# Routed experts after attention: bulk loads spread over groups, eight row buffers, table values read in fours, idle matmuls at the end of attention

### What is the reference?

```python
x = x + xattn(layernorm(x), ctx, ctx, Wq, bq, Wo, bo)
x = x + ffn(layernorm(x), wg1, bg1, wg2, bg2, We, be)

def xattn(q, k, v, Wq, bq, Wo, bo):
    qp, kp, vp = (t @ Wq.T + bq for t in (q, k, v))      # split into heads
    attn = softmax(einsum('blhe,bshe->bhls', qp, kp) / sqrt(E))
    return merge(einsum('bhls,bshd->blhd', attn, vp)) @ Wo.T + bo

def ffn(x, wg1, bg1, wg2, bg2, We, be):
    xf = x.reshape(-1, D)
    h = gelu(xf @ wg1 + bg1)
    probs = softmax((h @ wg2 + bg2)[:, :20])
    top_vals, top_idx = top_k(probs, 2)
    return sum over the two experts e of: top_val * (xf @ We[e] + be[e])
```

### What does the change do?

- Token tiles, expert weights and zeros are no longer issued in one block before the first group, but behind the groups of batches 0, 1 and 2.
- Row buffers go from four to eight; the first loads wait for attention up to its second last group, and not for its end.
- SyncE, VectorE and TensorE read table values four at a time into registers, and not one per tile.
- The ranks of a batch are made by five matmuls over all four token tiles at once, and not by fourteen. For batch 2 they come one unit earlier.
- In the last five units of attention, where no maxima are left to score, TensorE makes a 128x128 matmul of the identity into an unused bank at four places of each unit.
- Batch 3's second half: VectorE adds the projection from PSUM and makes the norm (before: a ScalarE copy, then GpSimd), its steps come at earlier tiles, and the last attention output is moved by ScalarE's queue.

```diff
-    ROWS_IN, ROWS_T, ROWS_OUT, FETCHED = 4, 3, 4, 8
+    ROWS_IN, ROWS_T, ROWS_OUT, FETCHED = 8, 3, 4, 8
...
-    LAST_HIDE, LAST_SCORE, LAST_RANK = ((2, 3), MAXB + 1), ((3, 0), MAXB + 2), ((3, 2), MAXB + 3)
-
-
-    T_ATT, T_PROJ, T_NORM, T_HIDE, T_SCORE, T_EXP, T_RANK = 3, 5, 13, 16, 19, 20, 26
+    LAST_HIDE, LAST_SCORE, LAST_RANK = ((2, 3), MAXB + 1), ((3, 0), MAXB + 2), ((3, 1), MAXB + 2)
+    WARM = MAXB + 3
+    GRIP = 4
+    T_ATT, T_PROJ, T_NORM, T_HIDE, T_SCORE, T_EXP, T_RANK = 3, 4, 9, 11, 14, 15, 21
...
+        def move_attn(eng, b, g):
+            eng.wait_ge(out_ready, NG * b + g + 1)
+            wait(eng, att_turned, 2 * (b - 1))
+            for j in range(GH):
+                eng.dma_start(attn[32 * j:32 * (j + 1), b % 2, g, :],
+                              attn_out[:, g % 2, j].rearrange("p t e -> p (t e)")).then_inc(attn_moved[b % 2][g], 16)
+        def phase(n):
+            return 0 if n < START[1] else 1
+        def looked_up(eng, table, taken, n, most):
+            ph = phase(n)
+            i = n - START[ph]
+            if i % GRIP == 0:
+                many = min(GRIP, TILES[ph] - i)
+                eng.load(taken[:many], table[0:1, ph, i:i + many])
+            return eng.snap(taken[i % GRIP], min_val=0, max_val=most[ph])
...
-        CONSTS = 12
+        CONSTS = 13
...
-            residual(B - 1, 0)
-            residual(B - 1, 1)
...
-            norm(B - 1)
...
             sp.dma_start(be_copy, be).then_inc(small_loaded, 16)
-            for c in range(B):
-                sp.dma_start(total[:, LT * c:LT * (c + 1), :],
-                             x[c].rearrange("(t p) d -> p t d", p=P)).then_inc(x_loaded, 16)
-            sp.wait_ge(consts_ready, CONSTS)
-            for ph in range(2):
-                sp.dma_start(xs[ph][0:PAST[ph]].rearrange("(e r) d -> r e d", e=NX)[0:P],
-                             zeros[:].unsqueeze(1).to_broadcast([P, NX, D])).then_inc(zeroed, 16)
-                sp.dma_start(xs[ph][PAST[ph]:PAST[ph] + P], zeros[:]).then_inc(zeroed, 16)
-            for e in range(NX):
-                sp.dma_start(we_t[:, e], we[e].rearrange("(k p) o -> p k o", p=P)).then_inc(we_loaded, 16)
+            def load_bulk(b, g):
+                if b == 0:
+                    sp.dma_start(total[:, LT * g:LT * (g + 1), :],
+                                 x[g].rearrange("(t p) d -> p t d", p=P)).then_inc(x_loaded, 16)
+                if b == 1:
+                    for e in range(g * NX // NG, (g + 1) * NX // NG):
+                        sp.dma_start(we_t[:, e], we[e].rearrange("(k p) o -> p k o", p=P)).then_inc(we_loaded, 16)
+                if b == 2 and g < 2:
+                    sp.wait_ge(consts_ready, CONSTS)
+                    sp.dma_start(xs[g][0:PAST[g]].rearrange("(e r) d -> r e d", e=NX)[0:P],
+                                 zeros[:].unsqueeze(1).to_broadcast([P, NX, D])).then_inc(zeroed, 16)
+                    sp.dma_start(xs[g][PAST[g]:PAST[g] + P], zeros[:]).then_inc(zeroed, 16)
             for b in range(B):
                 last = b == B - 1
...
                         load_stack(sp, b + 1, g)
+                        load_bulk(b, g)
                     if last and g == NG - 1:
...
                         sp.dma_start(be_rows, be_copy.partition_broadcast(P)).then_inc(be_loaded, 16)
-                    move_attn(b, g)
+                    if not (last and g == NG - 1):
+                        move_attn(sp, b, g)
+            taken = [sp.alloc_register(f"row{i}") for i in range(GRIP)]
             def load_rows(n):
-                ph = 0 if n < START[1] else 1
+                ph = phase(n)
                 wait(sp, rows_turned, n - ROWS_IN + 1)
                 if n == 0:
-                    sp.wait_ge(keyed_done, 5 * UNITS * NG * B)
+                    sp.wait_ge(keyed_done, 5 * UNITS * (NG * B - 2))
                     sp.wait_ge(zeroed, 64)
...
                         sp.wait_ge(scattered[c], 16 * PAIRS_IN)
-                row = sp.value_load(row_tab[0:1, ph, n - START[ph]:n - START[ph] + 1], min_val=0,
-                                    max_val=PAST[ph])
+                row = looked_up(sp, row_tab, taken, n, PAST)
                 sp.dma_start(rows_in[:, n % ROWS_IN, :], xs[ph][bass.ds(row, P), :]).then_inc(rows_loaded[n % ROWS_IN], 16)
             def store_rows(n):
-                ph = 0 if n < START[1] else 1
+                ph = phase(n)
                 sp.wait_ge(made_copied, n + 1)
...
                 sp.dma_start(ys[ph][at:at + P, :], rows_out[:, n % ROWS_OUT, :]).then_inc(made_stored[n % ROWS_OUT], 16)
...
                     copy_att(B - 1, 1, MAXB)
-                if n == T_PROJ:
-                    copy_proj(B - 1, 1, MAXB + 1)
                 if n == T_NORM:
...
                 if n == T_NORM + 1:
...
             normalise(B - 1, NG - 1, MAXB + 2)
+            residual(B - 1, 0, MAXB + 1)
             stats(B - 1, 0)
...
                 add_expert(n)
-                if n == T_PROJ + 1:
+                if n == T_PROJ:
+                    residual(B - 1, 1, MAXB + 1)
                     stats(B - 1, 1)
                     moments(B - 1)
+                if n == T_PROJ + 2:
+                    norm(B - 1)
                 if n == T_SCORE:
...
                 if n == T_EXP + 1:
...
                 last.then_inc(scores_done, 1)
+            def keep_warm():
+                nc.tensor.matmul(psum[:, WARM, 0:P], ident[:], ident[:], start=True, stop=True)
             def turn_max(count):
...
                 nc.tensor.transpose(psum[0:2 * GH * LT, SINGLE, 0:P], max_split[:].rearrange(
...
                 pe.wait_ge(either_ready, c + 1)
+                at = psum[:, bank, 2 * P:2 * P + (LT + 1) * NX].rearrange("p (t x) -> p t x", t=LT + 1)
+                nc.tensor.matmul(at, before[:], either[:], start=True, stop=False, skip_group_check=True)
                 for t in range(LT):
-                    at = psum[:, bank, 2 * P + t * NX:2 * P + (t + 1) * NX]
-                    nc.tensor.matmul(at, before[:], either[:, t, :], start=True, stop=(t == 0))
-                    for s in range(t):
-                        nc.tensor.matmul(at, ones[:], either[:, s, :], start=False, stop=(s == t - 1))
-                for t in range(LT):
-                    last = nc.tensor.matmul(psum[:, bank, 3 * P:3 * P + NX], ones[:], either[:, t, :],
-                                            start=(t == 0), stop=(t == LT - 1))
+                    last = nc.tensor.matmul(at[:, t + 1:], ones[:], either[:, t:t + 1].to_broadcast([P, LT - t, NX]),
+                                            start=False, stop=(t == LT - 1), skip_group_check=True)
                 last.then_inc(rank_done, 1)
             def turn_rows(n):
...
                 last.then_inc(rows_turned, 1)
+            taken = [pe.alloc_register(f"expert{i}") for i in range(GRIP)]
             def expert(n):
-                ph = 0 if n < START[1] else 1
+                ph = phase(n)
                 if n == START[ph]:
                     pe.wait_ge(expert_ready, ph + 1)
-                e = pe.value_load(expert_tab[0:1, ph, n - START[ph]:n - START[ph] + 1], min_val=0, max_val=NX - 1)
+                e = looked_up(pe, expert_tab, taken, n, (NX - 1, NX - 1))
                 pe.wait_ge(rows_copied, n + 1)
...
                 for k in range(KC):
...
                             if not maxima:
+                                if g > 2 or uu > 2:
+                                    keep_warm()
                                 return
...
                             scores((g + ahead) % NG, (FIRST + 4 * (UNITS * g + uu) + i) % ITEMS)
...
-            pe.wait_ge(logits_ready, B - 1)
+            pe.wait_ge(held_added, B - 1)
...
-                    pe.wait_ge(proj_copied, 2 * B - 1)
+                    pe.wait_ge(total_ready, 2 * B - 1)
```

More of the change, by code:

```diff
@@ L559, in attend_and_feed @@
         chosen = sb("chosen", [P, B, TOP_K, LT, NX], F32)
-        either = sb("either", [P, LT, NX], F32)
+        either = sb("either", [P, LT + 1, NX], F32)
         before = sb("before", [P, P], F32)
@@ L705, in _ @@
             nc.gpsimd.memset(zeros[:], 0.0).then_inc(consts_ready, 1)
+            nc.gpsimd.memset(either[:, LT], 0.0).then_inc(consts_ready, 1)
             nc.gpsimd.memset(moved_more[:], float(-2 * PAST[0])).then_inc(consts_ready, 1)
@@ L795, in place_max @@
                                      max_rows[n:n + HP * LT, :]).then_inc(max_placed, 16)
[L797 to L803, removed]
             for g in range(1, NG):
@@ L962, in _ @@
                             copy_att(B - 1, 0, MAXB)
-                        if last and (g, uu) == (3, 3):
-                            copy_proj(B - 1, 0, MAXB + 1)
             copy_out(NG * B)
+            move_attn(act, B - 1, NG - 1)
             for n in range(2):
@@ L1027, in stats, with residual, norm @@
                     nc.vector.bn_stats(stats2[:, t, :], total[:, LT * c + t, :]).then_inc(stats_done, 1)
```

(27 more changed lines are left out.)

### Where does the old version spend its time?

The page is one execution under the profiler, slowest core; times in us unless marked ns, Lnnn a source line. Parts: engine busy times, 40 slices in busy tenths (PEclk is TensorE's granted clock), DMA queues, the critical chain, the costliest instruction groups (busy, mean ns, idle before and its releaser), DMA issues.

```text
span 745.5 us, 10161 instructions
## 1 busy us (share of the span) xinstructions
PE 603.2 (81%) x3149; PEld 299.1 (40%) x3149; DVE 449.8 (60%) x747; ACT 363.3 (49%) x529; POOL 114.0 (15%) x124
## 2 busy tenths in 40 slices
PE   6878468579999999998999989988967787776670
PEld 5666123133333443335433335432425455443340
DVE  3887595558888788786788786861241224323332
ACT  4554004447877777774777875677321231111110
POOL 2000005000000012002221004030040301215314
PEclk9999655879999999997999998998557989799995
DMA  5997999953345422540642451000313333436535
GB/s 169 323 366 244 302 189 354 338 96 62 61 66 87 86 51 41 83 87 25 119 67 49 62 86 58 9 8 26 124 64 106 113 100 120 149 124 200 170 123 183
DMA packets 79205, 94.86 MB, mean 127 GB/s; under 512 B 18468, under 2 KB 62644, under 8 KB 79028
## 3 DMA queue, kind: packets, MB, share of 16 engines
q1 hardware_dynamic: 69748, 79.57, 42.1%
q0 software_dynamic: 3072, 8.39, 3.5%
q10 hardware_dynamic: 6336, 6.29, 2.6%
HBM read 53.71 MB, written 38.03 MB: 123 GB/s over the span
## 4 chain that ended last, share of the span: by engine, by line
PE 42%; ACT 10%; DVE 9%; DMA 9%; SPq 7%; issue 7%; POOL 2%; DVEq 2%; POOLq 0%; ACTq 0%
PE psum L1306 12%; PE psum L1296 10%; ACT probs L940 7%; DVE max_part L992 7%; DMA q_stack<-xs 6%; PE psum L1384 6%; PE psum L1271 4%; PE psum L1325 2%; PE psum L1372 2%; SPq L825 2%; DVEq L1174 2%; SPq L823 1%; PE psum L1285 1%; SPq L853 1%; DVE probs L1175 1%
## 5 line engine op out<-in xcount | busy, mean ns | idle before, releaser
L992 DVE TENSOR_REDUCE max_part<-psum 128x2 f32<-128x1024 f32 x256 | 295.8, 1218 | 79.7 <-PE psum L1271 78.3
L940 ACT ACTIVATE probs<-psum 128x1024 f32<-128x1024 f32 (+1 forms) x320 | 259.5, 852 | 131.2 <-PE psum L1296 124.4
L1296 PE MATMUL psum<-q_stack,k_stack 50*128 50x512 f32 x512 | 153.6, 498 | 30.2 <-DMA q_stack<-max_rows 16.7
L1306 PE MATMUL psum<-probs,v_stack 128*17 128x512 f32 x1024 | 146.6, 648 | 0.0
L1271 PE MATMUL psum<-k_stack,q_stack 48*128 48x512 f32 x512 | 127.6, 471 | 17.4 <-DVE max_part L992 12.9
L1296 PEld LDWEIGHTS psum<-q_stack,k_stack 50*128 50x128 f32 x512 | 63.0, 195 | 176.6 <-ACT probs L940 109.8
L1384 PE MATMUL psum<-we_t,probs 128*128 x280 | 88.8, 446 | 21.3 <-ACT probs L926 16.8
L1175 DVE TENSOR_TENSOR probs<-psum,k_stack 128x256 f32<-128x256 f32 x70 | 29.7, 424 | 118.8 <-PE psum L1384 99.9
L926 ACT ACTIVATE probs<-psum 128x256 f32<-128x256 f32 x70 | 26.8, 383 | 137.0 <-PE psum L1372 137.0
L1271 PEld LDWEIGHTS psum<-k_stack,q_stack 48*128 48x128 f32 x512 | 66.4, 206 | 56.3 <-DVE max_part L992 52.0
L1384 PEld LDWEIGHTS psum<-we_t,probs 128*128 128x128 f32 x280 | 54.1, 215 | 41.8 <-issue 36.2
(11 more groups left out here) (125 smaller groups left out, 406.1 us busy)
## 6 DMA issues: line engine op xcount, KB each, us to landing
k_stack<-k_parts SPq DMA_DIRECT2D x96, 128.0 KB, 4.8
q_stack<-xs SPq DMA_DIRECT2D x70, 128.0 KB, 2.1
ys<-probs SPq DMA_DIRECT2D x70, 128.0 KB, 1.7
k_parts<-stage SPq DMA_DIRECT2D x16, 512.0 KB, 7.6
q_stack<-q_parts SPq DMA_DIRECT2D x96, 64.0 KB, 3.9
xs<-zeros SPq DMA_DIRECT2D x2, 2560.0 KB, 11.0
we_t<-in_L_ffn_We_dram SPq DMA_DIRECT2D x20, 256.0 KB, 6.4
v_parts<-v_stage SPq DMA_DIRECT2D x8, 544.0 KB, 9.0
```

The lines of the kernel that those rows point to most:

```text
L940: nc.scalar.activation(probs[:, uu % 2, at:at + n, :], psum[:, bank:bank + n, :], ACT.Exp, scale=SCALE).then_inc(exp_done, 1)
L992: nc.vector.tensor_reduce(max_part[:, group % 2, 2 * h:2 * h + 2, t, half:half + 1], psum[:, bank:bank + 2, :], AX_X, ALU.max).then_inc(sc ...
L1296: last = nc.tensor.matmul(psum[:, KEYED + m - at if n == 2 else SINGLE, :], k_stack[rows, g, h, st * P:(st + 1) * P], q_stack[rows, g, h, ...
L1306: last = nc.tensor.matmul(psum[32 * j:32 * j + VW, OUTB, :], v_stack[:, g, st, j * VW:(j + 1) * VW], probs[:, uu % 2, GH * s + j, :], star ...
```

### How fast was the old version?

| what | value |
|---|---|
| median of 3 runs | 754.34 us (746.75 to 759.84) |
| the profiled execution | 747.23 us, span 745.5 us |
| TensorE matmuls, VectorE, ScalarE, GpSimd busy | 81%, 60%, 49%, 15% of the span |
| window 180 to 230 us (attention): TensorE busy, granted clock, DMA share | 47.53 us, 1.00, 0.49 |
| window 550 to 565 us (between attention and experts): the same | 6.41 us, 0.61, 0.17 |
| window 640 to 725 us (expert tiles): the same | 59.98 us, 0.92, 0.49 |
| chain of waits, 554.16 to 557.24 us | SyncE issuing the last four moves of attention output |
| chain of waits, 562.53 us and 727.65 us | first expert's matmuls; the last result stored |
| one tile at 659 us: two turns, four expert matmuls | 0.44 us, 1.13 us |

### What was predicted before the run?

It took a chain of waits through four stretches (start, attention end, handover, experts) to bound the kernel: 13 + 4 + 9 + 29 = 55 us, from 747.2 us profiled to 692; predicted 695 us, range 676 to 716.

### Faster or slower?

The edit saved 12.9% of the run time.

The kernel takes 655.59 us (median of 4 runs, 648.74 to 659.17) where the kernel before takes 751.44 us (746.75 to 759.84): a ratio of 0.871, interval 0.860 to 0.883. I had said 695 us, 676 to 716. Some executions of any of these kernels ran at a lower granted clock and over 1.5% above that kernel's fastest; the ratios leave them out, and without them the median of the kernel after is 654.1 us. The profiled executions have spans of 745.5 and 647.0 us, 98.5 us apart.

What follows compares the result with a forecast made beforehand.

Steps and rivals of the forecast that it cites:

- the time per expert tile: Expert stretch, 70 tiles: eight row buffers and one table read in four bring 2.36 us per tile to 1.95, 29 us gained.
- The table reads: Expert tiles: TensorE's 22.0 us of "issue" waits over 34 tiles taken as its own table value; counted within the 29 us.
- The rival that TensorE's own reads were the main brake: Expert tiles, posed in a follow-up: reads on TensorE's queue break its matmuls' overlap, adding 50 us or more; no chance given.
- The start: Before the second placing of maxima: with bulk loads spread behind later groups, TensorE's idle stretch goes, about 13 us.
- The strongest counter case: Bulk loads, 27 us of queue time, stall attention while experts stay at 2.36 us: about 755 us; within 2% given 0.03.
- The end of attention: From 515 to 550 us: idle matmuls and a five-matmul rank keep more of the granted clock, 4 us net.
- The handover: Attention to experts: earlier rank and looser wait let row tiles come while attention still runs, 9 us.

### Why was the prediction wrong?

**The main cause of the gain is the row buffers.** Put back from eight to four alone, the kernel took 697.2 us instead of 655.6, and 721.3 instead of 673.5 where each tile also reads its own table values: 42 to 48 us of the 96. Before, a load into one of four row buffers was issued only after the result of four tiles ago. A round of four tiles was one serial loop over the store issue, a table read, the load's flight of 2.1 us, turn, copy, matmuls and bias, and took 8.55 us in the trace, 2.14 per tile, while TensorE needs 1.08 when tiles follow each other. Eight buffers let twice as many tiles share a round, TensorE's wait for rows is gone from the trace (22.4 us in 85 before, 49.0 us with four buffers put back alone), and with the fewer table reads the stretch from the first expert matmul to the last store falls from 165.1 to 103.5 us. The Trainium skill, page "DMA: Bandwidth & Descriptors", section "Anatomy of one DMA — SWDGE (gpsimd) path", gives a transfer a fixed cost of about 2.0 us before the bytes count; the 2.10 us of a 128 KB load here is of that size, though SyncE's queue issued it and not GpSimd.

**The step that failed: the time per expert tile.** The prediction named the right loop and the right two remedies, more row buffers and fewer table reads, and then estimated 1.95 us per tile, from 0.44 us of turning plus 1.13 us of matmuls plus some for issue and for the last batch's steps: 29 us gained. Measured were 103.5 / 70 = 1.48 us with those steps in it, and 61.6 us gained. The 0.44 and 1.13 came from tiles that followed an idle gap. In a stream the same instructions add 0.22 and 0.86 us to the chain. I took the time of a starved engine's instructions for its floor. On this, the Trainium skill, page "TensorE: Matmul & The Clock Gate", section "Step-by-step: what each phase is for", says that a matmul alone also pays its fill and drain while one in a stream costs about its columns; the trace agrees in direction, with 1.13 against 0.86 us for the same four. With the stream's 1.08 in place of 1.57 the same sum would have been 1.95 - 0.49 = 1.46 us per tile, 63 us gained, and about 661 us in all. That step is the larger part of the miss, 32.6 of the 43.5 us between forecast and profiles; the rest is the attention stretch below. The 0.40 us per tile above 1.08 include the last batch's steps and, late in the stretch, stores of results that land after 4.5 to 5.6 us while VectorE waits for one of four result buffers.

**The table reads** were named rightly as a cost, but I read TensorE's 22.0 us of waits under "issue" as its own reads and had no price for those of the other two engines. One read per tile again, with eight buffers, costs 18 us; with four buffers 24 us, since there the reads of SyncE (0.27 + 0.15 us) and VectorE (0.31 + 0.19 us) also stand in the loop of four tiles, as its chain of waits shows. The rival that TensorE's own reads were the main brake falls: the reads of all three engines together took its tiles from 1.08 to about 1.29 us, and not back to 2.36.

**The start was right.** I said that the idle stretch behind the bulk loads would go, 13 us; it was 13.7, and with the loads in one block again the first attention output comes 14.1 us later and the kernel takes 672.9 us. The strongest counter case, that the loads would stall the groups they were moved behind, did not happen. Three groups of attention got longer in the trace, by 1.0 to 1.5 us. Two of them, at clocks of 0.93 and 0.88, took 23.75 and 27.86 us, as in the kernel before, in the run with fourteen rank matmuls, whose loads are spread too. The third, 25.2 to 26.3 us, is back at 25.2 without the idle matmuls.

**The end of attention was undersized**, 4 us said and 18.1 measured from the first to the last attention output. Part of the 18.1 is luck: the profiled execution was the fastest of the four and had the highest clock (0.934 against 0.912 to 0.921). The same stretch took 376.6 us in it and 394.7 before, but 382.1 without the idle matmuls, 384.4 with one table read per tile, 385.8 with that and four row buffers, and 389.2 with the bulk loads in one block: 5.5 to 12.6 us gained. With fourteen rank matmuls it took 387.6, no more than these. I counted the rank and the idle matmuls for the last group only. But the rank is run in three groups of attention, and each holds TensorE. As fourteen matmuls of 20 columns one rank took 4.7 to 6.2 us there, at clocks of 0.67 to 0.50, and as five of up to 100 columns 1.29 us at 1.00; at the same clock of 1.00 it is 3.20 against 1.29, and at 0.50 6.15 against 2.32. With fourteen again, those groups take 5.2, 5.1 and 3.6 us longer in the profile, and the kernel takes 5 to 8 us more. Of the last group's gain, 38.5 to 26.9 us, 3.6 came back with the long rank. The other 8 go with the granted clock, 0.61 before against 0.94 with the long rank put back. What raised it is open: without the idle matmuls the group ran at 0.76 and the kernel took the same 654.2 us, and the run with four row buffers had them and fell to 0.56. That the rank and the tables of batch 2 come one unit earlier was not tried by itself.

**The handover was oversized**, 9 us said and 5.1 measured. The rows are there early, but ScalarE now issues the four moves of the last attention output itself, 0.62 to 0.71 us each, ahead of its first copy of turned rows. The last attention copy starts at 520.1 us, the moves are issued from 522.4 to 525.0, and the first expert matmul waits for that ScalarE copy until 525.6.

### What carries over to other kernels?

Where a ring of N buffers is refilled only after the last step of the tile N back, time one whole round in the chain of waits (here 8.55 us for four tiles) and compare a tile's share of it with what the busiest engine needs. Take that need from tiles that follow each other without a gap: a starved engine's instructions look 1.3 to 2 times as long as they are in a stream (1.13 against 0.86 us, 0.44 against 0.22), and a gain reckoned from them comes out at half. Count tiny matmuls by their number and not by their columns, and in every group that has them. When a ring is made deeper, look which ring ends last next: here it is the four result buffers.

### What did the runs show of the hardware?

- A float32 matmul of 128 rows shows as two in the trace and costs by the piece when narrow. At a clock of 1.00 a rank of 28 pieces of 20 columns took 3.20 us, 0.11 each, with weight loads busy for all of it; one of ten pieces of 20 to 100 columns took 1.29 us, 0.13 each. At a clock of 0.50 the same two took 6.15 and 2.32 us.
- A table value read into a register by TensorE, SyncE and VectorE for every tile, and not four values for every fourth, costs about 18 us over 70 tiles with eight row buffers and 24 us with four.
- The granted clock of the same stretch differs between runs of nearly the same code: the attention group with the first rank in it ran at 0.94, 0.83 and 0.78 and took 27.2, 29.9 and 31.2 us; the last group ran at 1.00, 0.76 and 0.56. Differences of under 5 us in one group are not to be read as the effect of an edit from one profile.
- Twenty small identity matmuls in the last five units of attention changed nothing in the kernel's time that can be measured (654.2 us without, 655.6 with).
